# A two-layer transformer kernel on one core: the routed experts split into three stages, whole-array rough scores, and an overlapped binary feed-forward

**Trace summary.** One profiled execution on the slowest core, in us unless ns is written; L12 is line 12 of the kernel. 1 busy time (PEld: TensorE's weight loads), 2 busy tenths in 40 slices (PEclk: granted clock), 3 DMA queues, 4 the chain that ended last, 5 costly groups with the idle time before them and its releaser, 6 DMA issues. The chain is left out here.

```text
span 1087.0 us, 15645 instructions
## 1 busy us (share of the span) xinstructions
PE 909.5 (84%) x4858; PEld 531.4 (49%) x4858; DVE 637.2 (59%) x1439; ACT 445.8 (41%) x772; POOL 414.5 (38%) x429
## 2 busy tenths in 40 slices
PE   3688899984632999995999999999999999985676
PEld 2355556563521677774344444444444444333565
DVE  3366666764565454553555767767767676624464
ACT  1434444441320322220235555646464646452544
POOL 6233333321510001011007474747474645573243
PEclk9799999997555999996559999999999999998699
DMA  6311111111001000000000000000000000000011
GB/s 211 87 40 41 40 39 39 40 40 30 14 3 43 8 1 0 0 0 1 0 1 1 2 1 2 1 1 0 1 0 1 1 2 1 2 1 23 0 39 39
DMA packets 24528, 21.53 MB, mean 20 GB/s; under 512 B 6274, under 2 KB 19313, under 8 KB 24218
## 3 DMA queue, kind: packets, MB, share of 16 engines
q1 hardware_dynamic: 24090, 20.73, 7.1%
q0 software_dynamic: 384, 0.13, 0.1%
HBM read 10.22 MB, written 2.11 MB: 11 GB/s over the span
## 5 line engine op out<-in xcount | busy, mean ns | idle before, releaser
L1750 DVE TENSOR_REDUCE a_top<-a_ps_m 128x1 f32<-128x512 f32 x256 | 175.8, 690 | 116.5 <-PE a_ps_m L1530 116.5
L1668 ACT ACTIVATE a_expo<-a_ps_s 128x512 f32<-128x512 f32 x256 | 151.8, 598 | 115.2 <-PE a_ps_s L1540 111.8
L1481 POOL TENSOR_TENSOR a_expo_sum<-a_expo_sum,a_expo 128x512 f32<-128x512 f32 x112 | 143.7, 1283 | 19.2 <-ACT a_expo L1668 8.6
L1530 PE MATMUL a_ps_m<-a_key_hi,a_q_hi 64*128 64x512 f32 x256 | 132.6, 526 | 4.8 <-DVE a_top L1750 2.4
L1539 PE MATMUL a_ps_s<-a_q_both,a_key_hi 128*128 128x512 f32 x256 | 122.5, 478 | 2.1 <-ACT a_expo L1668 2.1
L1481 POOL TENSOR_TENSOR a_expo_sum<-a_expo 128x512 f32<-128x512 f32 x56 | 71.6, 1278 | 120.3 <-ACT a_expo L1668 119.7
L646 DVE TENSOR_TENSOR masked<-ps_e,causal 128x512 f32<-128x512 f32 x128 | 86.1, 683 | 51.6 <-PE ps_e L400 51.3
L1540 PE MATMUL a_ps_s<-a_q_hi,a_key_lo 128*128 128x512 f32 x256 | 101.8, 398 | 0.0
L1530 PEld LDWEIGHTS a_ps_m<-a_key_hi,a_q_hi 64*128 64x128 f32 x256 | 49.8, 197 | 101.5 <-issue 67.7
L1539 PEld LDWEIGHTS a_ps_s<-a_q_both,a_key_hi 128*128 128x128 f32 x256 | 48.4, 189 | 76.7 <-issue 45.0
L400 PE MATMUL ps_e<-q_heads,k_stack 128*128 128x512 f32 x128 | 62.8, 551 | 23.2 <-DMA q_heads<-q_stack 21.6
(11 more groups left out here) (318 smaller groups left out, 1682.0 us busy)
## 6 DMA issues: line engine op xcount, KB each, us to landing
q_heads<-q_stack SPq DMA_DIRECT2D x128, 64.0 KB, 2.0
x<-in_L_attn_x_dram SPq DMA_DIRECT2D x8, 256.0 KB, 2.8
gates<-gate_scratch SPq DMA_DIRECT2D x1, 2048.0 KB, 7.3
out_dram<-x SPq DMA_DIRECT2D x8, 256.0 KB, 2.3
spread_raw<-in_spread_dram SPq DMA_DIRECT2D x1, 1024.0 KB, 7.4
wmod<-in_L_wmod_dram SPq DMA_DIRECT2D x2, 384.0 KB, 3.6
f_wo<-in_L_attn_W_O_dram SPq DMA_DIRECT2D x1, 512.0 KB
z_w<-in_L_ffn_w_dram SPq DMA_DIRECT2D x2, 256.0 KB
```

Of the source, the lines that this page charges most:

```text
L1481: eng.tensor_tensor(expo_sum[:, h % RING, :], expo[:, h % RING, 0, :] if t == 1 else expo_sum[:, h % RING, :], expo[:, h % RING, t, :], AL ...
L1530: eng.matmul(ps_m[n % 2][:, :], q_hi[0:DKV, p, h, t * P:(t + 1) * P], key_hi[0:DKV, p, :], start=True, stop=True).then_inc(rough, 1)
L1668: eng.activation(expo[:, h % RING, t, :], ps_s[n % 2][:, :], ACT.Exp, scale=SCALE).then_inc(expo_done, 1)
L1750: eng.tensor_reduce(top[:, n:n + 1], ps_m[n % 2][:, :], AX.X, ALU.max).then_inc(top_done, 1)
```

**Old kernel.**

| what | before |
|---|---|
| median of 3 runs | 1103.42 us (1084.72 to 1108.79) |
| profiled execution, and its span | 1088.85 us, 1087.0 us |
| TensorE, VectorE, ScalarE, GpSimd busy | 84%, 59%, 41%, 38% |
| prepare; linear attention | 0 to 19.4 us; 19.4 to 266.5 us |
| norm and logits; routing chain | 266.5 to 307 us; 307 to 344.4 us |
| expert layers | from 344.4 us, first unit weighed at 357.6 us |
| prepare, GpSimd busy | 17.43 of 19.4 us |
| latent attention, 560 to 991 us | TensorE 417 us busy, VectorE 276, ScalarE 241 |
| first signs of the binary weights | at 1005.7 us, after 14.1 us in which ScalarE idled |
| feed-forward | ScalarE's first gelu ready at 1019.4 us; one sample each 8.16 us |

**Reference program.**

```python
# block 0, linear attention (16 heads of 8)
q, k, v = rope(silu(x @ Wq)), rope(silu(x @ Wk)), x @ Wv
out = layernorm(((q @ k.T) * tril) @ v * sigmoid(x @ Wg1 @ Wg2)) @ Wo
# block 0, experts: 8 routed (64 wide), 1 shared (256 wide); 512 + 256 columns = 6 units of 128
logits = x @ gate_w.T
rw = sparse_mixer_top4(logits[:, :8]); mask = rw > 0
mask = mask * (cumsum(mask, axis=0) <= capacity)          # over all 4096 rows
gw = softmax(where(mask, logits, -inf)); weights = [rw * sum(gw[:, :8]), gw[:, 8]] * mask
out = sum_e weights[:, e] * ((silu(x @ gate_e.T) * (x @ up_e.T)) @ down_e.T)
# block 1, latent attention (8 heads): softmax(q @ k.T * scale) @ v @ W_O + b_O
# block 1, feed-forward: gelu(x @ (alpha1 * sign(w1)).T + b1) @ (alpha2 * sign(w2)).T + b2
```

**Modification.** Nine stages become eight, cut in other places. `shared_expert` does norm, logits and the two shared units of each sample in one pass. `route` runs the VectorE chain while TensorE, ScalarE, GpSimd and VectorE do the 32 routed units without their weights: gate and up have three PSUM banks each, VectorE multiplies 14 units between steps of the chain, GpSimd the other 18 from copies that ScalarE makes; the running count over tiles is made by matmuls. `weigh_experts` multiplies the kept products by the weights and runs the down matmuls. Rough scores contract all 128 partitions (the sum is doubled, so the shift is halved). The binary weights are loaded during latent attention and binarised inside `feed_forward`, whose up products of the next sample alternate with the down products of this one. In `prepare` half of the zeroing is moved into linear attention, and the 1 MB spread table is built on ScalarE instead of loaded. Semaphores are cleared within later stages.

```diff
+    def zero_heads(self, eng, p):
+        eng.memset(self.v_heads[:, p, :, :, :].rearrange("p t j d -> p (t j d)"), 0.0)
+        return eng.memset(self.q_heads[:, p, :, :, :].rearrange("p g j n -> p (g j n)").bitcast(F32), 0.0)
...
                 eng.memset(w.minus_half[:, :], -0.5)
-                eng.memset(w.v_heads[:, :, :, :, :].rearrange("p a t j d -> p (a t j d)"), 0.0)
-                eng.memset(w.q_heads[:, :, :, :, :].rearrange("p a g j n -> p (a g j n)").bitcast(F32), 0.0)
+                eng.memset(w.spread[:, :, :, :].rearrange("p a g n -> p (a g n)").bitcast(F32), 0.0).then_inc(spread_zero, 1)
+                w.zero_heads(eng, 0)
...
                 front(0, 0)
                 norm_rstd(1)
+                w.zero_heads(eng, 1).then_inc(heads_zero, 1)
+                eng.wait_ge(heads_zero, 1)
+                k.sweep(eng)
...
-def routing(nc, a, k, r):
...
+def product3(eng, r, bank, hi, lo, s):
+    eng.matmul(bank[:, :], hi, r.h_hi[:, s, :], start=True, stop=False)
+    eng.matmul(bank[:, :], hi, r.h_lo[:, s, :], start=False, stop=False)
+    return eng.matmul(bank[:, :], lo, r.h_hi[:, s, :], start=False, stop=True)
 
+def shared_expert(nc, a, k, r):
...
+                def gate_up(s, u):
+                    n = s * 2 + u - DYN_UNITS
+                    if n >= 2:
+                        eng.wait_ge(silu_done, n - 1)
+                    product3(eng, r, ps_g[u % 2], r.gate_hi[:, u, :], r.gate_lo[:, u, :], s).then_inc(gate_done, 1)
+                    if n >= 2:
+                        eng.wait_ge(product_done, n - 1)
+                    product3(eng, r, ps_u[u % 2], r.up_hi[:, u, :], r.up_lo[:, u, :], s).then_inc(up_done, 1)
+                def down(s, u):
+                    eng.wait_ge(product_done, s * 2 + u - DYN_UNITS + 1)
+                    if u == DYN_UNITS and s > 0:
+                        eng.wait_ge(y_kept, s)
+                    for t in range(T):
+                        last = eng.matmul(ps_y[:, t * P:(t + 1) * P], product[:, u % 2, t * P:(t + 1) * P], r.down[:, u, :],
+                                          start=(u == DYN_UNITS and t == 0), stop=(u == UNITS - 1), skip_group_check=True)
+                    last.then_inc(down_done, 1)
+                def logits(s):
+                    for t in range(T):
+                        at = (s * T + t) * E_ALL
+                        last = eng.matmul(ps_l[:, at:at + E_ALL], hT[:, s % 2, t * P:(t + 1) * P], gateT[:, :], start=True, stop=True)
+                    last.then_inc(logits_done, 1)
...
+                eng.wait_ge(shared_hi, 3)
+                eng.wait_ge(shared_lo, 2)
+                for s in range(B):
                     eng.wait_ge(h_done, s + 1)
+                    if s + 1 < B:
+                        norm.tensor_turn(eng, ps_t, s + 1, 1 - s % 2)
+                    eng.wait_ge(h_kept, s + 1)
+                    eng.wait_ge(low_done, s + 1)
+                    gate_up(s, DYN_UNITS)
+                    if s > 0:
+                        down(s - 1, UNITS - 1)
+                    logits(s)
+                    gate_up(s, UNITS - 1)
+                    down(s, DYN_UNITS)
+                    if s < 3:
+                        turn_dyn(s)
...
+FIRST_EXP, COUNTING, PREFIX, SECOND_EXP = 6, 21, 22, 28
+BY_VECTOR = (1, 3, 5, 7, 10, 13, 16, 19, 21, 23, 25, 27, 29, 31)
+BY_POOL = tuple(n for n in range(B * DYN_UNITS) if n not in BY_VECTOR)
+def route(nc, a, k, r):
...
+                    if n >= SPARE * DYN_UNITS:
+                        eng.wait_ge(mask_done, 1)
+                    eng.wait_ge(silu_done, n + 1)
+                    eng.wait_ge(up_copied, i + 1)
+                    eng.tensor_tensor(r.product(s, u), silu_g[:, n % 4, :], up_kept[:, i % 3, :], ALU.mult).then_inc(product_done, 1)
+                k.sweep(eng)
...
+            def _(eng):
+                for n in range(B * DYN_UNITS):
+                    s, u = divmod(n, DYN_UNITS)
+                    flat = mask[:, :, :].rearrange("p t e -> p (t e)")
+                    if n == COUNTING:
+                        eng.wait_ge(consts_in, 3 * 16)
+                        eng.wait_ge(pool_done, 1)
+                        eng.wait_ge(mask_done, 1)
+                        for half in range(2):
+                            last = eng.matmul(ps_sums[:, half * P:(half + 1) * P], flat[:, half * P:(half + 1) * P], ones[:, :], start=True, stop=True)
+                        last.then_inc(sums_done, 1)
+                        eng.matmul(ps_in[:, 0:TILES * E_DYN], causal[:, :], flat, start=True, stop=False)
+                    if n == PREFIX:
+                        eng.wait_ge(sums_kept, 1)
+                        for half in range(2):
+                            last = eng.matmul(ps_in[:, 0:TILES * E_DYN], tile_sums[:, half, :], earlier[:, half, :], start=False, stop=(half == 1))
+                        last.then_inc(counted, 1)
+                    if n >= 3:
+                        eng.wait_ge(silu_done, n - 2)
+                    product3(eng, r, ps_g[n % 3], r.gate_hi[:, u, :], r.gate_lo[:, u, :], s).then_inc(gate_done, 1)
+                    if n >= 3:
+                        wait_up_read(eng, n - 3)
+                    product3(eng, r, ps_u[n % 3], r.up_hi[:, u, :], r.up_lo[:, u, :], s).then_inc(up_done, 1)
...
+                    if n in BY_POOL:
+                        i = BY_POOL.index(n)
+                        if i >= 3:
+                            eng.wait_ge(product_done, i - 2)
+                        eng.wait_ge(up_done, n + 1)
+                        eng.activation(up_kept[:, i % 3, :], ps_u[n % 3][:, :], ACT.Copy).then_inc(up_copied, 1)
...
+                def multiply(count=1):
+                    for _ in range(count):
+                        n = next(units)
+                        s, u = divmod(n, DYN_UNITS)
+                        eng.wait_ge(silu_done, n + 1)
+                        eng.wait_ge(up_done, n + 1)
+                        eng.tensor_tensor(r.product(s, u), silu_g[:, n % 4, :], ps_u[n % 3][:, :], ALU.mult).then_inc(vector_product_done, 1)
...
+                    last = eng.max_index(index[:, t, :], best[:, t, :], logits[:, t, 0:E_DYN])
+                    if t % 9 == 0:
+                        multiply()
+                then(last)
...
+                eng.tensor_scalar(mask[:, :, :], rw[:, :, :], 0.0, None, ALU.is_gt).then_inc(mask_done, 1)
+                eng.wait_ge(sums_done, 1)
+                eng.tensor_copy(tile_sums[:, :, :].rearrange("p h c -> p (h c)"), ps_sums[:, 0:2 * P]).then_inc(sums_kept, 1)
+                multiply()
+                eng.wait_ge(counted, 1)
...
-def expert_layers(nc, a, k, r, raw):
+def weigh_experts(nc, a, k, r, raw):
...
 
+                def weigh(s, u):
 
                     if u == 0:
                         eng.wait_ge(stacked_done, s + 1)
+                    if s > 0:
+                        eng.wait_ge(hidden_done, (s - 1) * DYN_UNITS + u + 1)
+                    eng.matmul(ps_w[u][:, :], pick[:, u, :], stacked[:, s % 2, :], start=True, stop=True).then_inc(weight_done, 1)
 
                 def down(s, u):
+                    eng.wait_ge(hidden_done, s * DYN_UNITS + u + 1)
+                    if u == 0 and s >= 2:
+                        eng.wait_ge(scaled_done, s - 1)
                     for t in range(T):
...
+                    weigh(0, u)
+                for s in range(B):
+                    if s + 1 < B:
+                        turn_weights(s + 1)
+                    for u in range(DYN_UNITS):
                         down(s, u)
+                        if s + 1 < B and u > 0:
+                            weigh(s + 1, u - 1)
+                    if s + 1 < B:
+                        weigh(s + 1, DYN_UNITS - 1)
 
...
-                    eng.matmul(ps_m[n % 2][:, :], q_hi[0:DKV, p, h, t * P:(t + 1) * P], key_hi[0:DKV, p, :],
+                    eng.matmul(ps_m[n % 2][:, :], q_hi[:, p, h, t * P:(t + 1) * P], key_hi[:, p, :],
                                start=True, stop=True).then_inc(rough, 1)
...
-                            if back is not None and h in (4, 5) and t % 2 == 0:
-                                quad_values(back, 1 - p, 0, (h % 2) * 2 + t // 2)
+                            if back is not None and h in (4, 5) and t == 2:
+                                quad_values(back, 1 - p, 0, (h % 2) * 2)
+                                quad_values(back, 1 - p, 0, (h % 2) * 2 + 1)
                             if nxt is not None and (h, t) == (6, 2):
...
-                        eng.tensor_scalar(shift[:, :], ps_f[TOP % 2][0:HT, 0:P], -1.0, None, ALU.mult).then_inc(emptied[TOP % 2], 1)
+                        eng.tensor_scalar(shift[:, :], ps_f[TOP % 2][0:HT, 0:P], -0.5, None, ALU.mult).then_inc(emptied[TOP % 2], 1)
...
-def binarise(nc, a, k, w):
...
+    def load(self, eng, a):
+        eng.dma_start(self.w1[:, :, :], a["L1_ffn_w1"].rearrange("(q p) d -> p q d", p=P)).then_inc(self.in_done, 16)
```

(134 more changed lines are left out.)

850 lines of the change are left out of this document (436 added, 414 removed).

**Estimate beforehand.** TensorE was taken to pace the three new expert stages, with VectorE holding the latent attention rounds. Gains of some 133 us from 1088.85 gave 956, runs somewhat higher: 958 us, 8 in 10 between 912 and 1005.

**Outcome.** Faster: a run takes 12.9% less time than it did.

| what | before | after |
|---|---|---|
| median (lowest to highest), 4 runs each | 1094.07 us (1084.2 to 1108.79) | 944.27 us (943.94 to 944.99) |
| ratio after to before | | 0.8708, 95% interval 0.8687 to 0.8729 |
| profiled execution's span | 1087.0 us | 943.1 us |

The change makes the kernel 13% faster; 958 us had been forecast. The executions of the kernel before fall into a faster pair (1084.2 and 1084.7 us) and a slower one (1103.4 and 1108.8 us), which goes with TensorE's granted clock (0.896 at 1084.9 us and 0.875 at 1107.0 us in later runs of it), and the ratio compares the faster pair with the four of the kernel after, which lie within 0.1% of each other.

A forecast was written before the change was run, and what follows sets the result against it.

The forecast's parts named there:

- Rough scores: Latent attention rounds: 0.4 us lost at each of 32 steps, 13 a round; VectorE then holds it: 9 in seven rounds, 63.
- First rough scores: First round of rough scores, ahead of the seven rounds: 4 us gained from the 128-partition contraction.
- Experts: Norm, routing and experts: about 227 us before, 178 after with TensorE pacing all three stages; gain near 45, taken as 40.
- the weighing: Third expert stage, weighing the kept products: about 5.6 us a sample, 57 us in all.
- The shared stage: First expert stage: shared units, transposes and logits about 6.5 us a sample (52), 14 for start and weights: 66 us.
- The routing stage: Second expert stage: 32 routed units of six matmuls 44 us, about 6 of stall, with the chain's ends 55 us.
- Its stall: Routing stage: about 6 us where TensorE needs the mask that VectorE, itself paced by the units, delivers late.
- Feed-forward: Feed-forward: alternating up and down, a sample from 8.2 to about 6.5 us (12); early load and overlapped binarisation save 9.
- Prepare: Prepare stage: loses about 5 us of its time, bound by GpSimd's zeroing.
- The rival: Expert stages stay at half clock, 150 us of matmuls doubling, VectorE holds rounds: about 1110 us; within 2% 0.03, slower 0.01.

**Why the prediction was right, and where its terms were off.**

**The outcome and its main cause.** The kernel takes 944.27 us, 0.8708 of the time before (0.8687 to 0.8729), and 958 us had been forecast, with 912 to 1005 as the range. Of the span 133 us were to go and 143.9 went, with errors that partly cancel: the experts gave 17.5 us more than forecast, the feed-forward 6.5 less. Two things carry the outcome. Latent attention lost 69.4 us, nearly all of it because its rough scores contract 128 partitions instead of 64: before, every 64-partition matmul among 128-partition ones ended 0.43 us after its neighbour, and the next 0.43 after it, where equal ones end 0.23 apart. With that edit alone in the old kernel the span fell by 70.3 us; with that edit alone undone in the new kernel it rose by 79, some 12 of them through a lower granted clock. Each of the two ran once; their steady rounds, 46.6 us with wide and 55.2 with narrow rough scores, repeat those of the new and the old kernel (46.6 and 55.8). The norm, routing and expert stages lost 57.5 us, because norm and routing now run under the matmuls of the units (undone one at a time, 17.7 and 14.5 us of the kernel) and because the matmul that spreads the routing weights is also 128 partitions wide now (14.4 us when done alone in the old kernel, together with the transposes that feed it).

The Trainium skill, "TensorEngine Tiling (Array Packing)", section "Key Properties", says that a change of the tiling mode drains TensorE. The traces agree as far as they show time: about 0.2 us are lost at the change to 64 partitions and 0.2 at the change back. Two 64-partition matmuls in a row don't pay it between them: at half clock in the kernel before one lasts 0.79 us and a pair 1.22, so they end 0.43 us apart, the pace of 128-partition ones at that clock.

**Rough scores: the size right, the reason half right.** The forecast was 13 us a round lost by TensorE, of which VectorE, in order and 38 us busy, would hold back 4, hence 9 in each of seven rounds; 63 in all and 61.9 measured. But VectorE does not hold the round: in a steady round of the new kernel TensorE is busy 44.76 of 46.64 us. It idles for VectorE's row maximum 0.7 us before one rough score and 0.2 at one other place, and two rough scores get their weights late for it (0.40 and 0.47 us) and end 0.2 to 0.3 us behind the pace: some 1.4 us, not 4. What TensorE won was less than forecast too: its busy time fell by 10.1 us and not 13. Part of that difference is visible: at four places of the new round the weights of an exact score wait for ScalarE's exponentials, and the matmul ends 0.51 us after the one before it instead of 0.23. One such load of weights (PEld), whose matmul starts with it at 643.00 us:

```profile
643.00 0.19 PEld L1727 LDWEIGHTS a_ps_s<-a_q_both,a_key_hi 128*128 128x128 f32 x1 [0.45 <-ACT a_expo L1857]
```

The rest of the difference stays open. That 9 us came out right is therefore partly luck: too large a gain was cut by a hold that was not there. The new round is still TensorE's.

**First rough scores: 4 us forecast, 7.5 measured.** With the rough scores made wide alone in the old kernel this stage took 46.1 us instead of 50.8, at a granted clock of 0.54: 4.7 us, near the forecast. The other 3 go with the clock, which the step left out. The old stage ran at 0.50 throughout, the new one at 0.67 on average: the full clock came in the middle of it (1.00 from 470 to 480 us) and fell to half again, where the old kernel first got it some 58 us after the stage began.

**Experts: 40 us forecast, 57.5 measured.** The terms themselves came to 49 us (227 for the old stages less 178 for the new), and were then cut to 40 out of caution; that cut is half of the miss, and the trace gave no reason for it. The three new stages were forecast at 66, 55 and 57 us and took 63.5, 59.0 and 48.4. The term that was mis-sized is the weighing: 5.6 us a sample were taken, and successive samples stand 4.94 us apart in the trace; with a short start and end that is nearly 9 us of the term. The shared stage was 2.5 us too high. The routing stage came out 4 us too short in the forecast. Its stall was in it, 6 us and 7.2 measured, and for the reason given, that VectorE is paced by the units: its own eight products ahead of the mask, and its waits for what they need, make some 10 of the 15.3 us by which the mask comes later than with nothing beside the chain. What was not in it: TensorE gets a clock of 0.66 for 9 us behind the stall, and VectorE's steps are slower beside GpSimd's multiplications (one 1.38 us instead of 0.28, another 2.21 instead of 1.22). So of the 31.5 us that the chain takes when nothing runs beside it, overlapping recovers 17.7.

How the 57.5 us divide is partly worked out: 14.4 for the wide weight matmuls, 21.4 of stage for the norm under the shared units (84.9 against 63.5), 17.7 of stage for the chain under the routed units (76.7 against 59.0): 53.5, and 4 that no run isolates. Each was measured in one kernel with the other parts as they were, so the sum is a reading and not a proof.

**Feed-forward: 21 us forecast, 14.5 measured.** From the start of binarisation to ScalarE's first gelu the time fell from 19.3 to 10.8 us, by 8.5 where 9 had been forecast: before, the first signs waited for the weights until 5.6 us into this stretch, and now ScalarE makes them as soon as the stretch begins. Of the other 12 us 6 came: a sample takes 7.31 us and not 6.5. The step took TensorE's busy time as the pace, without a wait, and TensorE stands still for 0.95 us of each sample. In the timeline after, one sample on VectorE, and TensorE's wait:

```profile
902.92 2.42 DVE L787 TENSOR_SCALAR n_xn<-x,n_moments,n_rstd 128x128 f32<-128x128 f32 x4 [1.65 <-POOL n_rstd L772]
905.26 0.68 DVE L2161 TENSOR_TENSOR d_scaled<-d_ps_y,d_gate_alpha 128x512 f32<-128x512 f32 x1
906.58 0.69 DVE L2149 TENSOR_TENSOR d_h_lo<-d_hT,d_h_hi 128x512 fp32r<-128x512 f32 x1
906.09 1.13 PE L2069 MATMUL d_ps_y<-b_sign2T,d_hidden 128*128 128x128 f32 x8 [0.80 <-DVE d_scaled L2161]
```

TensorE waits 0.80 us for the scaling of an earlier sample's output (second line), which frees its bank, and 0.15 us more ahead of the next up product, which needs the low part (third line). Both stand behind a normalisation that takes 2.42 us while GpSimd works, against 1.1 for the same operation in linear attention where it doesn't. This is read from the trace; no run tried another order.

**Prepare: 5 us forecast, 6.2 measured, and given back in linear attention.** That the second half of the zeroing would cost linear attention anything was not in the sum. GpSimd's memsets of 1.80 and 7.07 us held four VectorE steps, 1.12 us together elsewhere, for 8.88 us, and the first step of the attention's running state came 4.7 us later with the zeroing there than without. (That the stage as a whole grew by 3.7 us shows less: with the same code it took 245.3 us in another run, 5.5 less than here.) With both halves zeroed in prepare the kernel took 944.62 us (938.76 to 946.74): the move bought nothing.

**The rival.** That the new expert stages would stay at half clock (1110 us) did not happen: their clocks are 0.86, 0.91 and 0.93, against 0.50 in the old norm and routing, where TensorE was busy 28 of 78 us.

**What to carry to other kernels.**

Look in the timeline of TensorE for matmuls whose ends lie twice as far apart as their neighbours': here one 64-partition operand among 128-partition ones cost 0.4 us each time, and doubling or zero-padding the contraction took it away without more time for the matmul itself. A serial chain on VectorE can be hidden under matmuls that don't need it, but price what it gives back: the stall where its result is first needed, which other work put between VectorE's steps makes longer, the clock behind that stall, and VectorE's steps beside a busy GpSimd; here about 18 of 31.5 us were left. Moving work into a later stage's idle engine is no gain if that engine holds one that the stage needs.

**What the runs showed that had not been expected.**

- GpSimd can stop VectorE for the length of an instruction: 8.88 us instead of 1.12 for four steps beside memsets of 1.80 and 7.07 us. The Trainium skill, "SBUF — State Buffer", section "Who interferes with whom", says that VectorE in some of its modes needs a pair of ports that GpSimd uses too, and that whichever comes first holds them for a whole instruction. The trace agrees, for a GpSimd instruction that only writes.
- The granted clock of a fully busy TensorE can stay at half for long: with the narrow rough scores in the new kernel it was 0.50 until some 545 us, in windows where TensorE was busy 10.00 of 10 us, and the round there took 70.1 us instead of 55.2. With the wide ones it came back to 1.00 in the first rough scores, where TensorE was busy 7.13 of 10 us (470 to 480 us), and was at 0.53 again from 490 to 500 us. What makes the difference was not settled.
